# VectorE's wait for the transposes behind its first maximum, heads scaled ahead of side work, and exponentials one step later

**Trace summary.** How to read it: one execution, slowest core, us unless ns; L and a number is a source line. 1 busy time by engine, 2 the same in 40 slices (tenths; PEclk the granted TensorE clock), 3 DMA queues, 4 the chain that set the end, 5 groups by cost and what they waited for, 6 DMA issues and landing times.

```text
span 312.2 us, 11441 instructions; the slowest of 8 cores (306.2 to 312.2 us)
## 1 busy us (share of the span) xinstructions
PE 262.9 (84%) x4664; PEld 226.5 (73%) x4664; DVE 224.5 (72%) x424; ACT 188.1 (60%) x358; POOL 143.6 (46%) x230
## 2 busy tenths in 40 slices
PE   0877698797799889899999999997998988888993
PEld 0766676675587677688887777787888777767882
DVE  2899868788748786876668777574777878865672
ACT  3844546667746658656656667773568766655321
POOL 5264244655433536364553526643746564332331
PEclk9999659999969999999999999997999999799998
DMA  7950000441001010111102112221122211112213
GB/s 144 217 96 2 2 2 2 97 72 15 12 11 15 11 20 11 15 15 19 20 14 41 41 36 45 44 42 30 38 46 72 46 26 23 32 27 56 43 25 138
DMA packets 36960, 12.96 MB, mean 42 GB/s; under 512 B 32075, under 2 KB 34635, under 8 KB 36908
## 3 DMA queue, kind: packets, MB, share of 16 engines
q1 hardware_dynamic: 36620, 12.19, 20.0%
q10 hardware_dynamic: 288, 0.03, 0.1%
HBM read 6.71 MB, written 4.19 MB: 35 GB/s over the span
## 4 chain that ended last, share of the span: by engine, by line
PE 42%; DVE 37%; issue 7%; ACT 5%; DMA 3%; SPq 3%; POOL 1%; DVEq 0%; POOLq 0%; ACTq 0%
DVE row_max L798 10%; PE ps_pair L1258 9%; DVE prob L800 9%; PE ps_out L1302 8%; PE ps_score L1284 8%; PE ps_out L1349 7%; PE ps_pair L1331 6%; DVE by_head L828 4%; DVE x_var L816 3%; ACT prob L1088 2%; DMA x_rows<-in_x 2%; DVE mixed_fine L727 2%; PE ps_pair L1242 1%; PE ps_score L1411 1%; SPq L529 1%
## 5 line engine op out<-in xcount | busy, mean ns | idle before, releaser
L798 DVE TENSOR_REDUCE row_max<-ps_score 128x8 f32<-128x512 f32 x72 | 49.4, 686 | 39.3 <-PE ps_out L1302 39.0
L1284 PEld LDWEIGHTS ps_score<-z_t,q_t 32*128 32x128 f32 (+1 forms) x1664 | 49.5, 184 | 23.7 <-issue 23.3
L1258 PE MATMUL ps_pair<-z_t,w_score 128*128 128x128 f32 x384 | 59.0, 300 | 7.2 <-ACT u_t L988 6.6
L988 ACT ACTIVATE prob_t<-ps_out 128x1024 f32<-128x1024 f32 (+1 forms) x47 | 42.9, 912 | 32.1 <-PE ps_out L1302 32.0
L1284 PE MATMUL ps_score<-z_t,q_t 32*128 32x64 f32 (+2 forms) x1664 | 55.4, 273 | 8.0 <-DVE prob L800 3.7
L1349 PE MATMUL ps_out<-w_out,u_t 128*128 128x132 f32 x384 | 55.7, 291 | 3.3 <-issue 1.2
L1258 PEld LDWEIGHTS ps_pair<-z_t,w_score 128*128 128x128 f32 x384 | 49.8, 203 | 11.4 <-issue 8.8
L1349 PEld LDWEIGHTS ps_out<-w_out,u_t 128*128 128x128 f32 x384 | 50.0, 201 | 6.3 <-issue 4.3
L800 DVE TENSOR_TENSOR prob<-ps_score,row_max 128x512 f32<-128x512 f32 x72 | 49.8, 691 | 2.5
L1088 ACT ACTIVATE prob<-prob 128x1024 f32<-128x1024 f32 (+1 forms) x48 | 45.1, 940 | 8.7 <-DVE prob L800 8.5
L675 POOL TENSOR_TENSOR head_pairs<-by_head 128x256 f32<-128x256 f32 x47 | 35.0, 745 | 20.4 <-DVE by_head L828 20.1
(11 more groups left out here) (110 smaller groups left out, 293.1 us busy)
## 6 DMA issues: line engine op xcount, KB each, us to landing
x_rows<-in_x SPq DMA_DIRECT2D x8, 256.0 KB, 7.1
fine<-out_ring SPq DMA_DIRECT2D x48, 32.0 KB, 2.0
x_in<-fine SPq DMA_DIRECT2D x24, 64.0 KB, 2.5
out<-row_diffs SPq DMA_DIRECT2D x4, 256.0 KB, 2.8
x_rows<-fine_out SPq DMA_DIRECT2D x12, 64.0 KB, 2.2
fine_out<-out_ring SPq DMA_DIRECT2D x44, 16.0 KB, 1.6
coarse_rows<-low SPq DMA_DIRECT2D x4, 128.0 KB, 3.2
x_rows<-high SPq DMA_DIRECT2D x2, 256.0 KB, 4.1
```

The costliest lines, as they stand in the source:

```text
L798: nc.vector.tensor_reduce(most[:, slots], src[:, slots], AX.X, ALU.max).then_inc(s_max, 1)
L988: copy = lambda out, src, scale=1.0: nc.scalar.activation(out, src, ACT.Copy, scale=scale)
L1258: last = mm(out, w_score[:, g.weights, head], tokens, start=True, stop=True)
L1284: last = mm(ps_score[rows, s, to:to + g.length], q_t[chans, u % 2, asking], z_t[chans, p % 2, keys], start=True, stop=True)
```

**Old kernel.**

- median of 3 runs: 314.5 us (314.47 to 315.4)
- the profiled execution's own time: 313.96 us
- its span, slowest of 8 cores: 312.2 us (306.2 to 312.2)
- mean granted TensorE clock, by core: 0.952 to 0.970
- PE busy: 262.9 us, 84%
- DVE busy: 224.5 us, 72%
- ACT busy: 188.1 us, 60%
- POOL busy: 143.6 us, 46%
- chain that ended last: PE 42%, DVE 37%, issue 7%, ACT 5%

**Task.**

```python
for axis in (1, 2):
    X = _layernorm(x, g, b)
    Q = (X @ wq + bq).reshape(B, H, W, HEADS, KD)
    K = (X @ wk + bk).reshape(B, H, W, HEADS, KD)
    V = (X @ wv + bv).reshape(B, H, W, HEADS, KD)
    A = jax.nn.softmax(jnp.einsum('bqwnd,bkwnd->bwnqk', Q, K) * scale, axis=-1)
    Y = jnp.einsum('bwnqk,bkwnd->bqwnd', A, V)   # axis 2: along the other direction
    x = Y.reshape(B, H, W, HEADS * KD) @ wp + bp
```

**Change tried.** Three edits. VectorE's wait for the transposes of unit u - 2 stands ahead of the first subtraction and no longer ahead of the first maximum. The heads of unit n - 3 are scaled right behind the variances, ahead of the side work of the step. ScalarE exponentiates unit n - 1 in step n, not unit n, and the last unit behind the loop.

```diff
--- before.py
+++ after.py
@@ -787,8 +787,6 @@
                 dve.wait_ge(s_score, u + 1)
                 src = ps_score[:, :, 0:seg.slot].rearrange("p s (g k) -> p s g k", k=seg.length)
                 most = row_max[:, u % 2].rearrange("p (s g) -> p s g", s=CHUNK)
-                if u >= 2:
-                    dve.wait_ge(s_pt, u - 1)
                 dst = prob[:, u % 2, 0:seg.columns].rearrange("p (s g k) -> p s g k", s=CHUNK, k=seg.length)
                 wide = most.unsqueeze(3).to_broadcast([PART, CHUNK, 4, seg.length])
                 if seg.fine:
@@ -797,10 +795,14 @@
                         slots = slice(2 * half, 2 * half + 2)
                         nc.vector.tensor_reduce(most[:, slots], src[:, slots], AX.X, ALU.max).then_inc(s_max, 1)
                         dve.wait_ge(s_max, 2 * u + half + 1)
+                        if u >= 2 and half == 0:
+                            dve.wait_ge(s_pt, u - 1)
                         nc.vector.tensor_tensor(dst[:, slots], src[:, slots], wide[:, slots], ALU.subtract).then_inc(s_sub, 1)
                 else:
                     nc.vector.tensor_reduce(most, src, AX.X, ALU.max).then_inc(s_max, 2)
                     dve.wait_ge(s_max, 2 * u + 2)
+                    if u >= 2:
+                        dve.wait_ge(s_pt, u - 1)
                     nc.vector.tensor_tensor(dst, src, wide, ALU.subtract).then_inc(s_sub, 2)
 
             def start_norm(p):
@@ -911,6 +913,8 @@
                     scores_less_max(n)
                 if pair_at(n, SCALE) is not None:
                     variances(pair_at(n, SCALE))
+                if segment_of(n - 3):
+                    scale_heads(n - 3)
                 if pair_at(n, STATS) is not None and not place_of(pair_at(n, STATS))[0].rows:
                     start_norm(pair_at(n, STATS))
                 if n in ROW_SUM_STEPS:
@@ -942,9 +946,6 @@
                     coarse_mix(*COARSE_MIX_STEPS[n])
                 synthesis_work(n - SYNTHESIS_STEP)
 
-                if segment_of(n - 3):
-                    scale_heads(n - 3)
-
             for n in range(-4, STEPS):
                 if n in TREND_STEPS:
                     add_trend(TREND_STEPS[n])
@@ -1130,8 +1131,8 @@
                     copy_tokens(pair_at(n, TOKENS))
                 if pair_at(n, SCALE) is not None:
                     deviations(pair_at(n, SCALE))
-                if segment_of(n):
-                    exponentials(n)
+                if segment_of(n - 1):
+                    exponentials(n - 1)
                 if n in FIRST_WEIGHT_STEPS:
                     for part in FIRST_WEIGHT_STEPS[n]:
                         first_weights(part)
@@ -1169,6 +1170,7 @@
                     copy_mode_dft(MODE_COPY_STEPS[n])
 
             copy_attended(STEPS - 3)
+            exponentials(STEPS - 1)
             copy_transposed(STEPS - 2)
             copy_transposed(STEPS - 1)
             copy_attended(STEPS - 2)
```

**Outcome.** New time over old: 0.9482, so faster.

| | before | after |
|---|---|---|
| median | 314.49 us (4 runs, 313.17 to 315.4) | 298.95 us (4 runs, 296.85 to 301.35) |
| profiled execution, its own time | 313.96 us | 300.73 us |
| span of its slowest core | 312.2 us | 298.9 us |
| mean granted TensorE clock, by core | 0.952 to 0.970 | 0.951 to 0.971 |

The change makes the kernel faster, by 15.5 us at the medians. The ratio is 0.9482, with a 95% interval from 0.9386 to 0.9579. The ratio leaves out one run after, of 301.35 us, in which the cores of one die ran slower at a lower granted clock; the median includes it. The forecast was 303.5 us, between 297 and 311.

The account below looks back on a forecast made before the run. The prediction took most steps to be paced by TensorE, busy 84% of the span, or by a ring between TensorE and VectorE. Gains of 12 us and 2 us, less 3 us, made 11 us: 303.5 us, between 297 and 311.

Parts of the forecast that it names:

- The ring between TensorE's transposes and VectorE: Transposes, first maximum, subtractions, side work, heads' scaling, next transposes: a 5.52 us step that could shrink by about 0.6 us.
- steps which TensorE paces: Steps limited by TensorE's own work rather than by waits between it and VectorE; they were to gain nothing.
- Two places at which the ring opens: On VectorE, the 686 ns maximum overlaps the transposes and 0.48 us of side work leaves the path: over 1 us together.
- The cap: TensorE's own work, about 4.8 us in a step without a token transpose, limits the gain to about 0.6 us.
- ScalarE's share: Attended copies no longer held behind an exponential: a third of TensorE's 6.6 us before its queries, 2 us.
- The way to the other side: Transposes wait about 1 us for exponentials behind variance, logarithm and root in 15 or more steps: 319 us; slower, chance 0.10.
- the feared lower clock: TensorE falling to its lower clock in gaps where transposes wait for exponentials, part of the feared 319 us.
- The sum: 12 us plus 2 us, less 3 us for late exponentials and newly appearing waits: 11 us gained.

**Why the prediction was right in its direction and too small.**

The main cause is the moved wait. With VectorE's wait for the transposes behind its first maximum and nothing else changed, the kernel took 296.1 us, against 314.1 us before and 299.0 us with all three edits. The 95% intervals of the two ratios (0.936 to 0.949 alone, 0.939 to 0.958 in full) overlap, so no gain of the other two edits can be measured on top of it. In the traces they even cost about 3 us of core 0 outside a stretch with a pause: with all three edits a step took 4.71 us and not 4.62 us in units 26 to 35, and 5.19 us and not 4.81 us in units 43 to 47. These steps hold on all eight cores within 0.01 us, but in one profiled execution of each kernel.

- **The ring between TensorE's transposes and VectorE: right.** The prediction said that each paced step runs from transposes through maximum, subtractions and heads to the next transposes, and that the 0.69 us maximum can run beside the transposes. VectorE's 39.0 us of waits for transposes ahead of the maximum went, and with them TensorE's 13.2 us of waits for scaled heads. Two steps of the ring near 100 us went from 5.52 and 5.31 us to 4.65 and 4.91 us, on average the forecast 0.6 us. The prediction also said that steps which TensorE paces gain nothing: those of units 19 to 26 stayed at 4.65 and 4.66 us.
- **Two places at which the ring opens: only one was needed.** The prediction counted on the maximum (0.69 us) and on the side work (0.48 us), over 1 us together, and capped the gain of a step at 0.6 us by TensorE's own work, which it put at 4.8 us. The cap is there, and one edit alone reaches it: the moved wait alone gained 18.0 us and the heads ahead of the side work alone 10.0 us, but both together 16.9 us. With the moved wait alone the two steps near 100 us take 4.82 and 4.65 us, with no wait of TensorE named in them. The 4.8 us was meant for a step without the token transposes, which is the one of 4.65 us: the trace's five durations of it add up to 4.8 us, but they overlap at their ends.
- **ScalarE's share: the step that failed.** The prediction put a third of TensorE's 6.6 us of waits for the attended copy, 2 us, down to the later exponentials. With them alone the kernel was slower, 321.1 us against 314.1 us. The wait for the copy did fall to 2.3 us, but 8.2 us of waits for the exponential appeared ahead of the transposes. With the moved wait alone the copy's wait falls to 2.4 us in the old order: the maximum, the subtractions, the variance, the deviations, the exponential and the copy are one chain, and a maximum that runs beside the transposes lets all of it start up to 0.7 us earlier. Behind both edits on VectorE the later exponentials did take this wait down, from 5.3 to 2.7 us, but 4.3 us of waits for the exponential came for it.
- **The way to the other side was real, but only without the moved wait.** The prediction feared that the transposes would wait for exponentials that come behind variance, logarithm and root, for 319 us. Without the moved wait this is what happens (321.1 us with the later exponentials alone): a step of transposes, maximum, subtractions, variance, logarithm, exponential and transposes is 5.46 us. The waits were 14 of up to 0.8 us, and the feared lower clock had little part: the cores' mean granted clock was 0.948 to 0.966, against 0.952 to 0.970 before. With the moved wait the 0.7 us maximum leaves this chain too, and 5.46 less 0.7 is an estimate of 4.76 us, about what TensorE needs (4.65 to 4.82 us); the steps of units 29 to 33 after are 4.70 to 4.78 us. That is the likely reason why the later exponentials cost 7 us in two surroundings (321.1 against 314.1 us, and 311.2 against 304.1 us with the heads ahead) and nothing that the times can tell behind the moved wait (296.6 against 296.1 us).
- **The sum.** It was 12 us for the heads' waits, 2 us for the copies' and 3 us given back: 11 us. The traces of the slowest cores have 13.2, 3.9 (6.6 less 2.7) and 4.3 us (the new wait for exponentials), which makes 12.8 us, and their spans differ by 13.3 us (312.2 to 298.9). All three terms were too small, the second by half. The medians differ by 15.5 us, with an interval that holds 13.3 us; how much of the rest is the pause told of below isn't settled.

The method is what Perfetto Trace Analysis of the Trainium skill advises under Optimization Strategy: find the gaps of the busiest engine and the semaphore that ends them, then make that dependency start sooner. Here the gap was on TensorE (13.2 us) and the wait that could be moved on another engine, VectorE.

**What to carry to other kernels.**

A wait belongs directly ahead of the instruction that touches the buffer it guards: one wait moved past a 0.69 us instruction that didn't need it was worth 18.0 us over 48 steps, because each chain that was seen to pace a step (through the heads, the exponential or the attended copy) ran through it. When two edits shorten the same ring, their gains need not add up (18.0 and 10.0 us alone, 16.9 us together), since the next limit, here TensorE's 4.65 to 4.82 us a step, can be close behind; try each edit alone, for here one of three gave all of the gain. Moving work one stage later in a pipeline (here the exponentials) frees what stood behind it and delays who reads it; work out the length of the reader's chain first, for it cost 7 us where that chain was 5.46 us.

**What the runs showed of the hardware.**

**VectorE's side work slowed beside GpSimd.** With the heads ahead, the side work falls together with GpSimd's, and the same instructions take longer. From the groups by line, first of the kernel with the moved wait alone, then of the kernel after:

```profile
L875 DVE SCALAR_TENSOR_TENSOR att_coarse<-att_coarse,bands_coarse 64x256 f32<-64x256 f32 x4 | 1.5, 408 | 0.0
L879 DVE TENSOR_TENSOR mid_coarse<-att_coarse 64x256 f32<-64x256 f32 x4 | 1.5, 408 | 0.0
```

```profile
L875 DVE SCALAR_TENSOR_TENSOR att_coarse<-att_coarse,bands_coarse 64x256 f32<-64x256 f32 x4 | 3.1, 799 | 0.0
L879 DVE TENSOR_TENSOR mid_coarse<-att_coarse 64x256 f32<-64x256 f32 x4 | 3.2, 841 | 0.0
```

The timelines show the neighbours, first with the moved wait alone, then of the kernel after:

```profile
234.34 0.74 DVE L875 SCALAR_TENSOR_TENSOR att_coarse<-att_coarse,bands_coarse 64x256 f32<-64x256 f32 x2
...
235.11 0.61 POOL L634 TENSOR_TENSOR values<-z,ones_column 128x256 f32<-128x256 f32 x1 [1.60 <-PE ps_pair L1333]
```

```profile
237.72 0.61 POOL L634 TENSOR_TENSOR values<-z,ones_column 128x256 f32<-128x256 f32 x1 [1.70 <-PE ps_pair L1333]
237.84 1.52 DVE L875 SCALAR_TENSOR_TENSOR att_coarse<-att_coarse,bands_coarse 64x256 f32<-64x256 f32 x2
238.29 0.80 POOL L665 TENSOR_TENSOR z<-x_in,x_rstd 128x256 f32<-128x256 f32 x1
239.05 0.79 POOL L643 TENSOR_TENSOR x_square<-x_in 128x256 f32<-128x256 f32 x1
```

With the moved wait alone GpSimd is idle for 1.60 us up to 235.11 us, and the two instructions take 0.74 us; in the kernel after they take 1.52 us beside three of GpSimd's. The scaling of the heads, which reads PSUM, keeps its mean of 691 to 692 ns in both. SBUF — State Buffer of the Trainium skill, under Who interferes with whom, says that a VectorE instruction with two SBUF inputs contends with a GpSimd instruction that reads SBUF; the trace agrees, 408 against 799 ns. It is the likely reason why the heads ahead cost 0.35 us a step (4.81 against 5.16 us) in units 43 to 47, where VectorE of the kernel after shows no idle time from 234.65 us to 257 us. No run took GpSimd's work away with the order kept, so that this is the whole reason isn't shown.

**A pause inside TensorE's matmuls.** TensorE's timeline on core 5 of the kernel after:

```profile
199.23 0.67 PE L1286 MATMUL ps_score<-z_t,q_t 32*64 32x32 f32 x34
201.92 1.07 PE L1286 MATMUL ps_score<-z_t,q_t 32*64 32x32 f32 x30 [2.02 <-issue]
```

It stands still for 2.02 us behind the 34th of 64 matmuls, with no semaphore to wait for. The kernel before pauses behind the same 34th matmul, for 1.5 to 2.0 us, on seven of its eight cores; the kernel after does on two. By the busy times of three stretches of core 5 after (stretch us, length, busy us and count of PE, PEld, DVE, ACT and POOL, granted clock, DMA share, GB/s) the granted clock is 0.50 behind it, the lower of the two levels, 1.2 GHz; core 0, which had no pause, kept 1.00 there.

```profile
196.00:200.00 4.00, 3.85 (x116) 3.48 (x116) 3.08 (x8) 2.98 (x7) 2.27 (x5) 1.00 0.23 49
200.00:202.00 2.00, 0.08 (x4) 0.08 (x8) 0.70 (x2) 0.00 (x0) 1.92 (x5) 0.84 0.08 11
202.00:208.00 6.00, 6.00 (x68) 5.58 (x72) 1.87 (x4) 2.39 (x6) 0.43 (x1) 0.50 0.17 35
```

Core 6 after paused for 2.02 us too, and its clock stayed at 1.00:

```profile
202.00:208.00 6.00, 5.96 (x164) 5.46 (x157) 3.35 (x6) 3.27 (x8) 1.96 (x4) 1.00 0.18 36
```

From unit 35 to unit 38 core 5 takes 19.3 us, core 6 16.6 us and core 0 14.3 us. So the pause cost about 2.3 us and the lower clock, where it followed, another 2.7 us.

The cause shows in the traces of all eight kernels. 39 of their 64 cores pause there, for 1.5 to 2.3 us, always behind the same matmul. The DMA queue that the profile calls q8 instruction brings 16384 bytes at a time. On each of the 39 cores its last packet ahead of the pause starts only 0.1 to 0.9 us before that matmul ends; on each of the 25 others it starts 3.2 to 3.9 us before. So TensorE most likely stands still because its next instructions are loaded too late. No run changed the loading, and why it is late on some cores and not on others stays open; the edits don't decide it, for the kernel with the moved wait alone pauses on six cores. Runtime: NRT & Kernel Launch of the Trainium skill says under Instruction fetch mechanics that the refill of instructions is mostly hidden. The 25 cores without a pause agree with that, and the other 39 don't at this place.
